# A graph layer's edge loop: second map three pairs ahead, first maps of two quads in the two row halves

### Which function is being tuned?

```python
h = maximum(layernorm(x), 0)
x1s, x1v = linear maps of h, gated by two node attributes      # the table that edges read
weight = silu(edge_length_embedded @ W_fc1) @ W_fc2            # [E,10] @ [10,100], then @ [100,192]
w0, w1, w2, w3 = weight[:, :64], weight[:, 64:128], weight[:, 128:160], weight[:, 160:]
gs, gv = x1s[edge_src], x1v[edge_src]                          # 200,000 gathered rows
mid0a = w0 * gs * e_s
mid0b = w3 * einsum('euc,ec->eu', gv, e_v) / sqrt(3)
mid1a = w1[:, :, None] * gs[:, :, None] * e_v[:, None, :]
mid1b = w2[:, :, None] * gv * e_s[:, :, None]
agg = segment_sum(concat(mid0a, mid0b, mid1a, mid1b), edge_dst) / 4
out = x + C_S * self_connection(h) + C_X * linear maps of agg   # per node
```

### Which lines change?

The edge lengths of the two quads of a body lie in partitions 0 to 63 and 64 to 127 of one buffer, with the first weights in both halves, and the two first maps are made together, once a body, as four matmuls of 64 rows and 256 columns that alternate between the halves. The second map of a pair is made three pairs before its sums. VectorE makes the one-hot rows of the next pair at the end of a pair, which also frees that pair's weight slot, and its products come in another order. Each engine reads the word of the next quad during this one. TensorE's order of work is now one for quads with and without a window step, with the branch behind the first part; ScalarE, too, reads its count during the quad before. The loads of lengths run four quads ahead.

```diff
-        lens = sb("lens", [P, BQ, QT * P])
+        lens = sb("lens", [P, QT * P])
...
-                        eng.reg_load(word, row[0:1, bass.ds(g * BQ + (table * QUADS + s), 1)])
-                        quad(s, g, eng.snap(word), enter, window)
+                        def fetch():
+                            eng.reg_load(words[(s + 1) % BQ],
+                                         row[0:1, bass.ds(g * BQ + (table * QUADS + s + 1), 1)])
+
+                        quad(s, g, eng.snap(words[s]), enter, window, fetch)
...
             def load_len(s, q):
-                sp.dma_start(lens[0:NBAS, s, :], len_T[:, bass.ds(q * QT * P, QT * P)]).then_inc(len_loaded[s], 16)
+                sp.dma_start(lens[HALF * s:HALF * s + NBAS, :], len_T[:, bass.ds(q * QT * P, QT * P)]
+                             ).then_inc(len_loaded[s], 16)
...
                         take(sp, len_free)
-                        load_len((s + 3) % BQ, g * LQ + (s + 3))
+                        load_len(s % BQ, g * LQ + (s + 4))
...
-            act.dma_start(wfc1[0:NBAS, 0:H], w["W_fc1"]).then_inc(fc_loaded, 16)
+            for k in range(2):
+                act.dma_start(wfc1[HALF * k:HALF * k + NBAS, 0:H], w["W_fc1"]).then_inc(fc_loaded, 16)
...
+            def make_hot(n, cols):
+                return nc.vector.tensor_tensor(hot[:, n], iota_f[:].unsqueeze(1).to_broadcast([P, 2, P]),
+                                               rel[:, cols].unsqueeze(2).to_broadcast([P, 2, P]), ALU.is_equal)
+
             def pair(s, h, g, round_):
                 n = s * 2 + h
-                take(dve, prod_free)
-                nc.vector.tensor_tensor(hot[:, n], iota_f[:].unsqueeze(1).to_broadcast([P, 2, P]),
-                                        rel[:, bass.ds(g * BT + n * 2, 2)].unsqueeze(2).to_broadcast([P, 2, P]),
-                                        ALU.is_equal).then_inc(wts_free, 1)
...
                 nc.vector.tensor_reduce(prod[:, n, :, 0, S:MID], dot[:, h].rearrange("p j c u -> p j u c"),
                                         AX.X, ALU.add).then_inc(prod_ready, 1)
+                take(dve, prod_free)
+                make_hot((n + 1) % BP, bass.ds(g * BT + (n * 2 + 2), 2)).then_inc(wts_free, 1)
...
+            def map_part(s, a, z):
+                h = HALF * s
+                return nc.tensor.matmul(bank_a[s][:, a:z], wfc1[h:h + HALF, :], lens[h:h + HALF, a:z],
+                                        start=True, stop=True, skip_group_check=True)
+
+            def first_maps():
+                take(pe, len_loaded[1], 16)
+                take(pe, len_loaded[0], 16)
+                for a in range(0, QT * P, 2 * P):
+                    for s in (1, 0):
+                        op = map_part(s, a, a + 2 * P)
+                        if a:
+                            op.then_inc(pre_ready, 1)
...
-            def steady(s, enter, window):
-                q = parity(window)
-                take(pe, b_free)
-                second_map(1 - s, 0)
-                take(pe, prod_ready)
-                for j in range(2):
-                    tile_sum(2 * s, j, q)
-                take(pe, hid_ready)
-                second_map(1 - s, 1)
-                first_map(1 - s)
-                take(pe, prod_ready)
-                for j in range(2):
-                    tile_sum(2 * s + 1, j, q)
+            def ahead(s, h):
+                if h == 0:
+                    take(pe, hid_ready)
+                    second_map(1 - s, 1)
+                    if s == 0:
+                        first_maps()
+                else:
+                    take(pe, b_free)
+                    second_map(s, 0)
+
+            def quad(s, g, word, enter, window, fetch):
+                ahead(s, 0)
+                fetch()
...
+                    for h in range(2):
+                        if h:
+                            ahead(s, 1)
+                        take(pe, prod_ready)
+                        for j in range(2):
+                            tile_sum(2 * s + h, j, q)
```

More of the change, by code:

```diff
@@ L47 @@
 SC = 2 * CH
+HALF = P // 2
 FAR = 1.0e6
@@ L105, in gnn_kernel @@
         outs = sb("outs", [P, 2, D])
-        rel = sb("rel", [P, TILES])
+        rel = sb("rel", [P, TILES + 2])
         nb = sb("nb", [P, NB + 1])
@@ L187, in gnn_kernel @@
         len_free = sem("len_free")
+        len_mapped = sem("len_mapped")
         attr_free = sem("attr_free")
@@ L228, in quads @@
             reps = passes(eng)
-            word = eng.alloc_register("quad_word")
+            words = [eng.alloc_register(f"quad_word{s}") for s in range(BQ)]
             win = eng.alloc_register("window")
@@ L240, in quads @@
             with eng.Fori(0, reps) as rep:
+                eng.reg_load(words[0], row[0:1, table * QUADS:table * QUADS + 1])
                 with eng.If(rep > 0):
@@ L302, in _ @@
             reps = passes(sp)
-            take(sp, len_free)
+            sp.wait_ge(len_mapped, 1)
             load_len(0, 2)
+            sp.wait_ge(len_mapped, 2)
+            load_len(1, 3)
             take(sp, attr_free)
@@ L320, in _ @@
                 take(sp, attr_loaded[s], 16)
+            take(sp, len_loaded[1], 16)
         @block.gpsimd
@@ L432, in _ @@
             silu(0)
-            act.sem_inc(len_free, 1)
+            act.sem_inc(len_mapped, 1)
             silu(1)
-            act.sem_inc(len_free, 1)
+            act.sem_inc(len_mapped, 1)
             act.sem_inc(wts_free, BP - 1)
@@ L493, in advance, with quad @@
                     act.nop()
-            def quad(s, g, count, enter, window):
+            late = act.alloc_register("late_windows")
+            act.reg_mov(late, 0)
+            def quad(s, g, count, enter, window, fetch):
                 take(act, attr_loaded[s], 16)
                 scale(s, 0)
+                fetch()
                 scale(s, 1)
                 silu(s)
+                if s == 0:
+                    act.reg_add(late, late, count)
+                    count = act.snap(late)
                 with act.If(count > 0):
@@ L503, in quad @@
                     act.nop()
-            quads(act, 1, quad, advance)
+                if s == 0:
+                    act.reg_mov(late, 0)
+            quads(act, 1, quad, lambda enter: act.reg_mov(late, 1))
             act.drain().then_inc(attr_free, 1)
+            act.drain().then_inc(b_free, 1)
             for k in range(NB, NB + 5):
@@ L633, in _ @@
             dve.wait_ge(dst_loaded, 16)
-            nc.vector.tensor_copy(rel[:], dst_i[:])
+            nc.vector.memset(rel[:, TILES:], 0.0)
+            nc.vector.tensor_copy(rel[:, 0:TILES], dst_i[:])
             dve.drain()
-            nc.vector.scalar_tensor_tensor(out=rel[:], in0=wb[:, 0:TILES], scalar=-float(P), in1=rel[:],
+            nc.vector.scalar_tensor_tensor(out=rel[:, 0:TILES], in0=wb[:, 0:TILES], scalar=-float(P), in1=rel[:, 0:TILES],
                                            op0=ALU.mult, op1=ALU.add)
@@ L687, in pair @@
                 nc.vector.tensor_tensor(dot[:, h], gv, wts[:, n, :, 1:4, S:MID], ALU.mult).then_inc(dot_done, 1)
-                op = nc.vector.tensor_tensor(prod[:, n, :, :, 0:S], wts[:, n, :, :, 0:S],
-                                             G[:, n, :, 0:S].unsqueeze(2).to_broadcast([P, 2, 4, S]), ALU.mult)
+                op = nc.vector.tensor_tensor(prod[:, n, :, 1:4, S:MID], gv,
+                                             wts[:, n, :, 0:1, S:MID].to_broadcast([P, 2, 3, V]), ALU.mult)
                 if h:
                     op.then_inc(idx_free, 1)
-                nc.vector.tensor_tensor(prod[:, n, :, 1:4, S:MID], gv,
-                                        wts[:, n, :, 0:1, S:MID].to_broadcast([P, 2, 3, V]), ALU.mult
+                nc.vector.tensor_tensor(prod[:, n, :, :, 0:S], wts[:, n, :, :, 0:S],
+                                        G[:, n, :, 0:S].unsqueeze(2).to_broadcast([P, 2, 4, S]), ALU.mult
                                         ).then_inc(g_free, 1)
@@ L697, in pair @@
                                         AX.X, ALU.add).then_inc(prod_ready, 1)
-            def quad(s, g, word, enter, window):
+                take(dve, prod_free)
+                make_hot((n + 1) % BP, bass.ds(g * BT + (n * 2 + 2), 2)).then_inc(wts_free, 1)
+            def quad(s, g, word, enter, window, fetch):
                 round_ = dve.snap(g * 16 + 16).with_bounds(min_val=16, max_val=16 * BODIES)
@@ L717, in between @@
                 dve.drain()
+                make_hot(0, slice(0, 2))
                 entered(enter(), slice(TILES - 1, TILES), slice(NB, NB + 1))
+            take(dve, prod_free)
+            make_hot(0, slice(0, 2)).then_inc(wts_free, 1)
             quads(dve, 0, quad, between)
@@ L763, in _ @@
                                      skip_group_check=True).then_inc(viol_sum, 1)
+            def map_part(s, a, z):
+                h = HALF * s
+                return nc.tensor.matmul(bank_a[s][:, a:z], wfc1[h:h + HALF, :], lens[h:h + HALF, a:z],
```

(44 more changed lines are left out.)

### What does the profiler show before the change?

The page is one execution under the profiler, slowest core; times in us unless marked ns, Lnnn a source line. Parts: engine busy times, 40 slices in busy tenths (PEclk is TensorE's granted clock), DMA queues, the critical chain, the costliest instruction groups (busy, mean ns, idle before and its releaser), DMA issues. The chain is left out here.

```text
span 2388.9 us, 64593 instructions
## 1 busy us (share of the span) xinstructions
PE 2235.3 (94%) x9333; PEld 1500.4 (63%) x9334; DVE 1718.6 (72%) x4719; ACT 1884.1 (79%) x7078; POOL 1615.8 (68%) x1595
## 2 busy tenths in 40 slices
PE   7989999999999999999999999999999999999987
PEld 7956656666666666666666666666666566666655
DVE  8757777777777777777777777767777666766765
ACT  5878888888888888878778777878777777777765
POOL 1067777777777777777777667767666666666663
PEclk9989999999999999999999999999999999999999
DMA  5423323233332333333223223323222232222222
GB/s 178 147 62 70 69 67 71 69 71 72 70 72 69 73 73 72 71 73 70 70 68 71 69 67 74 70 68 74 70 70 67 68 71 68 68 67 69 70 64 52
DMA packets 252877, 176.29 MB, mean 74 GB/s; under 512 B 147935, under 2 KB 223432, under 8 KB 252854
## 3 DMA queue, kind: packets, MB, share of 16 engines
q0 software_dynamic: 75792, 129.45, 22.2%
q1 hardware_dynamic: 147772, 30.25, 6.5%
q10 hardware_dynamic: 29290, 16.31, 2.3%
HBM read 159.78 MB, written 16.05 MB: 74 GB/s over the span
## 5 line engine op out<-in xcount | busy, mean ns | idle before, releaser
L378 POOL DMA_INDIRECT G<-x_table,idx x1568 | 1605.5, 1024 | 682.6 <-issue 379.4
L447 ACT ACTIVATE work<-bank_b,attr 128x96 f32<-128x96 f32 x6272 | 1526.5, 360 | 451.4 <-ACTq L216 422.8
L839 PE MATMUL bank_c<-work 128*128 128x384 f32 x3136 | 1170.5, 493 | 47.6 <-PEq L216 35.7
L839 PEld LDWEIGHTS bank_c<-work 128*128 128x128 f32 x3136 | 567.1, 190 | 487.8 <-issue 322.1
L771 PEld LDWEIGHTS bank_b<-wfc,hid 128*128 128x128 f32 x3144 | 546.1, 191 | 277.6 <-issue 111.8
L771 PE MATMUL bank_b<-wfc,hid 128*128 128x192 f32 x3144 | 647.8, 329 | 57.9 <-PEq L216 57.0
L688 DVE TENSOR_TENSOR work<-work,G 128x512 f32<-128x512 f32 x784 | 536.8, 685 | 0.0
L687 DVE TENSOR_TENSOR dot<-G,work 128x192 f32<-128x192 f32 x784 | 280.3, 358 | 307.6 <-DVEq L216 284.7
L680 DVE TENSOR_TENSOR work<-iota_f,rel 128x256 f32<-128x256 f32 x784 | 330.6, 422 | 200.6 <-DVEq L216 185.5
L767 PE MATMUL bank_a<-lens,wfc 128*128 128x512 f32 x790 | 406.2, 596 | 4.7 <-PEq L216 4.7
L696 DVE TENSOR_REDUCE work<-dot 128x64 f32<-128x192 f32 x784 | 286.2, 365 | 0.0
(11 more groups left out here) (88 smaller groups left out, 681.4 us busy)
## 6 DMA issues: line engine op xcount, KB each, us to landing
G<-x_table,idx POOLq DMA_INDIRECT x1568
lens<-in_len_T SPq DMA_DIRECT2D x395, 20.0 KB
xin<-in_x SPq DMA_DIRECT2D x14, 560.0 KB, 5.2
x_table<-nodes SPq DMA_DIRECT2D x14, 560.0 KB, 3.3
xw<-in_x ACTq DMA_DIRECT2D x98, 80.0 KB
out<-outs ACTq DMA_DIRECT2D x97, 80.0 KB
idx<-in_src_q SPq DMA_DIRECT2D x396, 2.0 KB
attr<-in_attr_q SPq DMA_DIRECT2D x394, 8.0 KB
```

Source lines behind the costliest of these rows:

```text
L378: pool.indirect_dma_start(out=G[:, n, j, :], out_offset=None, in_=x1, in_offset=bass.IndirectOffsetOnAxis(ap=idx[:, s, h * 2 + j:h * 2 + j ...
L447: op = nc.scalar.activation(wts[:, r, j, c, :], bank_b[h][:, col:col + MID], ACT.Copy, scale=attr[:, s, 2 * h + j, c:c + 1])
L839: op = nc.tensor.matmul(bank_c[:, bass.ds(q, 1), 0:FEAT].rearrange("p o f -> p (o f)"), hot[:, n, j, :], prod[:, n, j].rearrange("p c f -> ...
```

### How fast was the old version?

| what | value |
|---|---|
| time, median of 3 runs | 2391.47 us (2390.55 to 2391.83) |
| profiled execution: own time, span | 2390.76 us, 2388.9 us |
| TensorE matmul busy | 2235.3 us (94%) |
| TensorE weight loads busy | 1500.4 us (63%) |
| ScalarE busy | 1884.1 us (79%) |
| VectorE busy | 1718.6 us (72%) |
| GpSimd busy | 1615.8 us (68%) |
| DMA | 74 GB/s mean |

### What was predicted before the run?

Gathers were to set the pace before 900 us, TensorE and the waits on it increasingly after. About 0.5 us a quad there summed by stretch to 96 us of gain, giving 2295 us, range 2245 to 2350.

### What happened to the run time?

Change in run time: -4.8%.

The changed kernel takes 2275.49 us (median, 2272.89 to 2278.28) against 2391.28 us (the median of four runs; the table ahead has that of the first three): 115.8 us less, a ratio of 0.9516 with a 95% interval of 0.95 to 0.9533. Its profiled execution has a span of 2271.1 us.

What follows compares the result with a forecast made beforehand.

Steps and rivals of the forecast that it cites:

- What bounds the loop: Edge loop: gathers fill 299 of 300 us from 300 to 600 us; nearly nothing gained before 900 us.
- GpSimd's waits for a free slot: GpSimd, 300 to 2300 us: 230.8 us of waits, about all that can come back; about 135 us stay.
- The stages: Gain by stretch: about 10 us in 900:1200, about 22 us each in three to 2100, 20 us behind: 96 us.
- The row halves: TensorE's first maps: two beside each other take some five eighths of their present time, 0.3 to 0.4 us less a quad.
- The work made ahead: Stalls around a window step: earlier second map, one-hot rows and words hide perhaps another 0.15 to 0.2 us a quad.
- The bad case: TensorE's first maps: halves do not overlap, costing 1 us or more per two quads in looser stretches; near 2430 us.

### Why the prediction came out in time and missed in its shares

**The main cause.** The kernel went from 2391.28 to 2275.49 us, and what did most of it is that TensorE makes the second map of a pair (its edge weights) three pairs ahead of its sums instead of two. With that alone undone the kernel took 2360.18 us (84.7 us of the 115.8 us gone); with the first maps over full rows and one-hot rows and words late, so that of these parts only the third pair ahead was left, it took 2305.26 us (87.5 us faster than before). Both times TensorE's idle time moved by some 62 us, from 119.7 to 182.3 us in the first and from 153.6 to 91.2 us in the second. The first maps of a body move by a pair together with the second map, and no run separates them.

How it works is read from timelines: with two pairs ahead, the map of a pair stands in TensorE's order behind earlier sums, those wait for the products, and the products for ScalarE, which has run dry. Behind a window step (where the sums pass on to the next 128 destination nodes) ScalarE scaled one pair, stood 1.3 us, scaled the next; with a third map in hand it scaled two in one run (3.82 us). It stopped 423 times between 300 and 2200 us ahead of scaling, before the change and with only this part undone; 290 times after it, and 298 times with this part left and the others out. The stops tell two pairs ahead from three, but not the time: with the row halves undone alone there were 275 in a kernel 27.7 us slower than the changed one, and with the second map, one-hot rows and words all as late as before 386 in a kernel 21.9 us slower than one with 423.

**What bounds the loop: right.** The forecast said that up to 900 us the gathers set the pace and next to nothing would be gained. From 300 to 600 us both kernels issue 230 gathers, and from 600 to 900 us it is 228 after 224. With half the gathers left out of the changed kernel, the time fell by 84.3 us, all of it gained over the first 1321 us of the changed kernel, and the stretch from 300 to 600 us passed 254 tiles instead of 230, so those gathers were the limit there, as their 229.94 us of busy time plus 0.30 us between any two (299 of 300 us) had said. That GpSimd's waits for a free slot, 230.8 us up to 2300 us, bound what could come back, also held: between 300 and 2200 us they went from 209.6 to 121.6 us, where about 135 us of the 230.8 us were forecast to stay.

**The stages: right to 1800 us, low behind.** Forecast were 10 us of gain in 900 to 1200 us, 22 us in each of the three stretches of 300 us after it, and 20 us behind 2100 us. The counts of gathers rose by 7, 17, 17 and 19, which at 1.34 to 1.41 us each is 9, 23, 23 and 27 us; compared at the same tile, some 30 us more came behind 2100 us.

**The row halves: over-sized.** The prediction took five eighths of the first maps' time, 0.3 to 0.4 us less a quad (four tiles), and made this the larger term. The overlap is as it said: eight matmuls over 64 rows that alternate between the halves hold TensorE for 1.06 us, where eight over all 128 rows hold it for 1.72 us, a factor of 0.62. The Trainium skill, TensorEngine Tiling (Array Packing), section Key Properties, says that tiles of the array execute their matmuls independently; these times agree that the two overlap, though by 0.62 and not by one half. What the sum left out is 0.1 us on each side of that block, so that a body of two quads went from 9.48 to 9.02 us, 0.23 us a quad. The same section of the Trainium skill says that changing the tiling mode drains the engine, which fits those 0.2 us a body; no run here separates a drain from the rest of the switch. In all, the first maps' busy time fell from 406.2 to 227.9 us, 27.3 us of it by making them together. Little of that came through: with the halves undone alone the kernel took 2303.14 us, a loss of 27.7 us, or about 0.15 us a quad behind 1200 us, and with the halves kept but second map, one-hot rows and words all as late as before it took 2382.07 us, a gain of 10.8 us. There the freed time came back in part as a wait of TensorE's sums for products: 103.7 us between 300 and 2200 us, against 31.4 us in the kernel before.

**The work made ahead: under-sized, and one part with the wrong sign.** It was given 0.15 to 0.2 us a quad for the earlier map, one-hot rows and words together, as an estimate that no row stands behind. The 84.7 us fall nearly all behind 900 us (from 600 to 900 us the two-ahead kernel passes 227 tiles, the changed one 228), on some 240 quads: about 0.35 us each for the second map alone. Making the one-hot rows at the end of the pair before was counted as a help and is a cost: put back to the start of their own pair, which moves them only behind the read of the word and the work of a window step, the kernel took 2260.31 us, 15.2 us faster than the changed one. Why is open. The single losses, 27.7 and 84.7 less 15.2, sum to 97.2 of 115.8 us; the rest lies in words read early, in the changes of order that every run kept (first maps of a body together, products, ScalarE's count) and in how the parts act together, and was not divided further.

**The bad case: did not come, and its figure was loose.** The prediction put the kernel at 2430 us if the halves did not overlap and cost 1 us or more per body of two quads in the looser stretches. The kernel before had some 96 bodies left at 1200 us, so that by this price the loss would be about 96 us, or about 60 us with the forecast gain of the work ahead set against it: an estimate nearer 2450 than 2430 us. The halves did overlap.

**The number.** 2295 us was forecast, 2275.49 measured, inside 2245 to 2350. The term for the halves was too large and the one for the work ahead too small, and that they made up for each other was luck. What the forecast had read from rows was where the loop had room to gain, by stage and by GpSimd's waits.

### What carries over to other kernels?

In a ring of engines, the engine with the highest busy share (TensorE, 94%) need not gain by less work: it gains only where its next input is already there. One more item in hand (84.7 us) was worth three times what shorter first maps were (27.7 us), and without that item the shorter maps, with all else kept, brought 10.8 us. Look in the timeline for the place where the engines that feed it stand in turn. Ask next which stretches another engine bounds outright, by its busy time plus the fixed gap between its instructions, since no gain is to be had there. When a change has several parts, run each undone alone: here one that was meant to help cost 15.2 us.

### What did the runs show of the hardware?

- Two streams of fp32 matmuls in the two row halves, issued in turn, took 1.06 us for 1.72 us, not half, and the matmuls right ahead of such a block and right behind it took 0.1 us longer each.
- An indirect gather of 128 rows costs GpSimd 1.02 us, and 1.01 us at half the rate, with 0.30 us to the next: 1.3 us a tile. An engine that shows 77% busy (229.98 of 300 us) was full. Full is not yet the limit: from 1500 to 1800 us it showed 77% too (230.75 us), and half the gathers gained nothing there.
